# Three-stage block: another VectorE and GpSimd order in the expert stage, and another opening of the last stage with data kept in SBUF

## What was changed

Expert stage: the first shared group's low half comes before the statistics of batch 1; the chain of ranks, places, reach, tiles, lanes and table is spread over groups 7 to 14 (7 to 12 before), with the gates of the tokens at group 13; the next batch's output banks are awaited one by one; GpSimd waits for the second batch's norm before it mixes. Batch 0's rows, the places, the shares and the last stage's constants, with the first context, stay in or are loaded early to buffers that outlive the expert stage. Last stage, batch 0: eight PSUM banks in place of two, energies read from PSUM, statistics tile by tile, softmax scaled on ScalarE, the attention's products undivided; four mixings stay in the opening and twelve go into the first four tiles. Batch 1's attention starts two tiles later (its exponentials likewise, its transposes one).

```diff
+class Kept:
+    EARLY = 9
+        self.x0 = sb("x0", [P, LT, D])
+        self.where = sb("where", [P, 2, TT], U32)
+        self.gate = sb("gate", [P, 2, TT])
+        self.early = sb("early", [P, sum(sizes)])
...
@@ moe_block, sync
-            sp.wait_ge(where_done, 1)
-            sp.dma_start(routes, where_u[:]).then_inc(routes_out, 16)
-            sp.wait_ge(scaled_done, 1)
-            sp.dma_start(scales, scaled[:]).then_inc(routes_out, 16)
             send_x1s(B - 1)
+            sp.wait_ge(split_hi, 2 * len(ORDER))
+            sp.wait_ge(split_lo, 2 * len(ORDER))
+            for dst, src in kept.next_stage(w):
+                sp.dma_start(dst, src).then_inc(kept.early_in, 16)
@@ moe_block, gpsimd
+            pool.wait_ge(xn_done, 2 * LT)
             BEFORE = 4
@@ moe_block, vector
             split(1)
+            shared_lo(0)
             stats_of(1)
...
                 if g == RANK_AFTER + 1:
+                    ranks_of()
+                if g == RANK_AFTER + 2:
                     places()
-                    token_gates()
                 if g in SPLIT_AT:
                     split(SPLIT_AT[g])
-                if g == RANK_AFTER + 2:
+                if g == RANK_AFTER + 3:
                     reach()
-                if g == RANK_AFTER + 3:
+                if g == RANK_AFTER + 4:
                     tile_of()
-                if g == RANK_AFTER + 4:
+                if g == RANK_AFTER + 5:
                     lane_of(0)
+                if g == RANK_AFTER + 6:
                     lane_of(1)
-                if g == RANK_AFTER + 6:
+                if g == RANK_AFTER + 7:
+                    token_gates()
+                if g == RANK_AFTER + 8:
                     table_of()
@@ moe_block, tensor
-                    else:
-                        pe.wait_ge(x1s_done, LT * b)
                     for i in range(LT):
+                        if g:
+                            pe.wait_ge(x1s_done, LT * (b - 1) + i + 1)
...
-                if g == RANK_AFTER + 5:
+                if g == RANK_AFTER + 7:
                     token_table()
@@ ffn_block
+    FIRST_AT = dict(experts=2, norm2=3, qk=3, energy=4, exp=6, xq=6, probT=8, product=10, norm3=11, xT=13)
+    LATER_AT = dict(experts=0, norm2=1, qk=1, energy=2, exp=4, xq=5, probT=7, product=9, norm3=10, xT=12)
+    MIX_UP, MIX_DOWN = {0: (4, 5), 1: (6, 7), 2: (10, 11), 3: (14, 15)}, {1: (8, 9), 2: (12, 13)}
...
+        four = (prep[0], prep[1], bank_g, bank_u)
+        first_use = (bank_g, bank_u, *bank_out, *four, *bank_out, *four, *four)
+        def bank(use, b):
+            return prep[use % 2] if b else first_use[use]
...
@@ ffn_block, gpsimd
-            pool.wait_ge(routes_in, 32)
@@ ffn_block, scalar
             qk_of(0)
-            copy_energy(0, range(LT))
-            mix(0)
+            split(0)
+            exp_of(0)
+            normalise_first()
             copy_xq(0, range(DT))
-            exp_of(0)
             copy_probT(0, range(LT))
-            mix(1)
-            split(0)
-            mix(2)
+            mix(range(LT))
             turn_hi(0, range(DT))
@@ ffn_block, vector
-            add_experts(0)
-            norm_of(0, 0, x2_done, LT)
-            max_of(0, range(LT))
+            for i in range(LT):
+                add_expert(0, i)
+                ins = stats_of(0, x2_done, i + 1, i)
+                if 0 < i < LT - 1:
+                    max_of(0, (i - 1,))
+            variance(ins)
+            max_of(0, (LT - 2, LT - 1))
+            norm_of(0, 0)
+            inverse_first()
+            split(0)
             xq_lo(0, range(DT))
-            normalise(0)
             probT_lo(0, range(LT))
-            mix(0)
-            x3_of(0, (0, 1))
-            mix(1)
-            split(0)
-            x3_of(0, (2, 3))
-            norm_of(1, 0, x3_done, LT)
+            for i in range(LT):
+                x3_of(0, (i,))
+                ins = stats_of(0, x3_done, i + 1, i)
+            variance(ins)
+            norm_of(1, 0)
+            mix(range(LT))
             turn_lo(0, range(DT))
-            mix(2)
...
@@ ffn_block, tensor
             energies(0, range(LT))
-            mix(0)
             turn_x(XQ, 0, 0, range(DT))
             turn_prob(0, range(LT))
-            product(0, (0, 1))
-            mix(1)
-            product(0, (2, 3))
-            mix(2)
+            product(0, range(LT))
+            mix(range(LT))
             turn_x(XT, 1, 0, range(DT))
...
                     if t:
+                        if b == 0:
+                            pe.wait_ge(mix_lo, max(t, LT))
                         tile_down(t - 1, (t - 1) % 2, b, first=t == 1, last=t == FT)
+                    if b == 0:
+                        mix(MIX_DOWN.get(t, ()))
```

More of the change, by code:

```diff
@@ L12 @@
+import itertools
 from contextlib import ExitStack
@@ L785, in _, with __init__, sb, next_stage @@
             sum_of(NS - 1)
-def moe_block(nc, w, x1, x1s, xn_rows, expert_out, routes, scales, w_mix):
+class Kept:
+    EARLY = 9
+    def __init__(self, nc, stack):
+        def sb(name, shape, dt=F32):
+            return stack.enter_context(nc.sbuf_tensor("kept_" + name, shape, dt))
+        self.early_in = stack.enter_context(nc.semaphore("kept_early_in"))
+        self.x0 = sb("x0", [P, LT, D])
+        self.where = sb("where", [P, 2, TT], U32)
+        self.gate = sb("gate", [P, 2, TT])
+        sizes = (CT * L, CT * P, CT * P, P, P, 2, 2)
+        self.early = sb("early", [P, sum(sizes)])
+        ends = list(itertools.accumulate(sizes))
+        parts = [self.early[:, end - size:end] for size, end in zip(sizes, ends)]
+        self.ctxs, self.w_q, self.w_k = (part.rearrange("p (c n) -> p c n", c=CT) for part in parts[:3])
+        self.ident, self.hada, self.b_qk, self.gates = parts[3:]
+    def next_stage(self, w):
+        return ((self.ctxs, w["ctx_t"][0].rearrange("(c p) l -> p c l", p=P)), (self.w_q, w["w_q"]), (self.w_k, w["w_k"]),
+                (self.b_qk[:, 0:1], w["b_q"]), (self.b_qk[:, 1:2], w["b_k"]), (self.ident, w["ident"]), (self.hada, w["hadamard"]),
+                (self.gates[:, 0:1], w["g_xattn"][1:2].partition_broadcast(P)),
+                (self.gates[:, 1:2], w["g_ffn"][1:2].partition_broadcast(P)))
+def moe_block(nc, w, x1, x1s, xn_rows, expert_out, w_mix, kept):
     ORDER = [NE, NE + 1] + list(range(NE))
@@ L835, in moe_block @@
         ones16 = sb("ones16", [P, P], F16)
-        raw_up = sb("raw_up", [P, 2, 2, DT * P])
+        raw_up = [kept.early[:, 0:2 * DT * P].rearrange("p (t q) -> p t q", t=2), sb("raw_up", [P, 2, DT * P])[:]]
         raw_dn = sb("raw_dn", [P, 2, 2, D])
@@ L839, in moe_block @@
         dn = sb("dn", [P, 2, HT, D], F16)
-        xs = sb("xs", [P, B, LT, D])
+        xs_rest = sb("xs_rest", [P, B - 1, LT, D])
+        xs = [kept.x0, *(xs_rest[:, b] for b in range(B - 1))]
         xn = sb("xn", [P, 2, LT, D])
@@ L857, in moe_block @@
         ge = sb("ge", [P, 3, TT])
-        scaled = sb("scaled", [P, 2, TT])
+        scaled = kept.gate
         chosen = sb("chosen", [P, 2, NE, TT])
@@ L872, in moe_block @@
         where = sb("where", [P, 2, TT])
-        where_u = sb("where_u", [P, 2, TT], U32)
+        where_u = kept.where
         passed = sb("passed", [P, RT, NE])
@@ L1248, in members, with ranks_of @@
                 nc.vector.tensor_copy(upto16[:], upto[:]).then_inc(member_done, 1)
-            def places():
+            def ranks_of():
                 dve.wait_ge(rank_done, 1)
@@ L1260, in places @@
                 link(nc.vector.scalar_tensor_tensor(rank[:], over(base[:], 2, [P, NE, TT]), float(P), rank[:], ALU.mult, ALU.add))
+            def places():
                 for k in (0, 1):
@@ L1266, in places @@
                 link(ins)
-                nc.vector.tensor_copy(where_u[:], where[:]).then_inc(where_done, 1)
+                nc.vector.tensor_copy(where_u[:], where[:])
                 link(nc.vector.tensor_tensor(passed[:], over(ends[:], 1, [P, RT, NE]), over(tile_no[:], 2, [P, RT, NE]), ALU.is_le))
@@ L1585, in sem @@
             return stack.enter_context(nc.semaphore("ffn_" + name))
-        ident = sb("ident", [P, P])
-        hada = sb("hada", [P, P])
-        gates = sb("gates", [P, 2])
+        ident, hada, gates, w_q, w_k, b_qk, ctxs = kept.ident, kept.hada, kept.gates, kept.w_q, kept.w_k, kept.b_qk, kept.ctxs
+        where, gate = kept.where, kept.gate
         tanh_g = sb("tanh_g", [P, 2])
@@ L1603, in ffn_block @@
         wo = sb("wo", [P, 2, FT, D], F16)
-        ctxs = sb("ctxs", [P, CT, L])
         qk = sb("qk", [P, 2, L])
-        xs = sb("xs", [P, 2, LT, D])
+        xs = [kept.x0, sb("xs", [P, LT, D])]
         xn = sb("xn", [P, LT, D])
@@ L1684, in read_last @@
                 eng.wait_ge(qk_done, 2 * b + use + 1)
+            elif use < XQ and b == 0:
+                eng.wait_ge(exp_done, use - ENERGY + 1)
             elif use < XQ:
-                eng.wait_ge(energy_done, LT * b + use - ENERGY + 1)
```

(130 more changed lines are left out.)

163 lines of the change are left out of this document (85 added, 78 removed).

## The program it belongs to

```python
# layer 0: x1 = x + tanh(g) * ssm(ctx, norm(x));  x2 = x1 + tanh(g) * moe(norm(x1))
logits = xf @ gate_w                                   # 2048 tokens, 8 experts, 2 chosen
top_logits, top_idx = top_k(logits, 2); top_gates = softmax(top_logits)
routed = sum of gates * (gelu(xf @ w1[e] + b1[e]) @ w2[e] + b2[e])
shared = gelu(xf @ shared_w1 + shared_b1) @ shared_w2 + shared_b2
# layer 1: attention over the context (no values: x is multiplied by the map), then the ffn
query = ctx @ Wq.T + bq; key = ctx @ Wk.T + bk         # 4 batches of 512 x 256
attention = softmax(query @ key.T)
x_m = norm(x2) "bln,bmn->blm" attention                # added to x2 with a gate
# ffn: silu(x @ W1.T) * (x @ W3.T), a Walsh-Hadamard transform over 2048, then @ W2.T
```

## Baseline

| | before |
|---|---|
| median (3 runs) | 1503.19 us (1502.09 to 1511.15) |
| profiled execution | time 1512.36 us, span 1510.5 us |
| busy PE / DVE / ACT / POOL | 84% / 65% / 39% / 38% of the span |
| mean granted TensorE clock | 0.881 |

### One profiled run, no edit

How to read it: one execution, slowest core, us unless ns; L and a number is a source line. 1 busy time by engine, 2 the same in 40 slices (tenths; PEclk the granted TensorE clock), 3 DMA queues, 4 the chain that set the end, 5 groups by cost and what they waited for, 6 DMA issues and landing times. The chain is left out here.

```text
span 1510.5 us, 18612 instructions
## 1 busy us (share of the span) xinstructions
PE 1269.6 (84%) x6433; PEld 698.4 (46%) x6434; DVE 982.7 (65%) x1328; ACT 584.0 (39%) x945; POOL 570.5 (38%) x370
## 2 busy tenths in 40 slices
PE   7786877788667747979998567999999999999998
PEld 3444534545444423435777333444445444544443
DVE  6898999999999957695665456645453435333222
ACT  4556855846766722434444233421121012101000
POOL 0766975985897605626664202000200020000000
PEclk8885985796557967989999878999999999999999
DMA  6001103103010046457654424211400030000000
GB/s 241 4 15 56 56 15 112 56 1 113 1 56 28 0 156 231 131 163 240 192 174 146 178 84 153 70 57 43 125 0 1 0 126 1 0 1 28 1 0 28
DMA packets 47008, 116.53 MB, mean 77 GB/s; under 512 B 6964, under 2 KB 8244, under 8 KB 45656
## 3 DMA queue, kind: packets, MB, share of 16 engines
q1 hardware_dynamic: 38952, 88.57, 16.7%
q0 software_dynamic: 7984, 27.01, 6.3%
HBM read 84.20 MB, written 31.36 MB: 77 GB/s over the span
## 5 line engine op out<-in xcount | busy, mean ns | idle before, releaser
L296 POOL TENSOR_TENSOR s_drive<-s_du,s_b_all 128x1024 f32<-128x1024 f32 x128 | 303.1, 2384 | 135.9 <-DVE s_state L566 97.5
L566 DVE TENSOR_TENSOR_SCAN s_state<-scan_decay,s_drive 128x1024 f32<-128x1024 f32 x128 | 290.6, 2275 | 5.0 <-POOL s_drive L296 2.8
L699 PE MATMUL scan_turned<-s_ident,s_state 128*128 128x128 f32 x1024 | 190.8, 340 | 85.0 <-DVE s_acc L578 66.0
L699 PEld LDWEIGHTS scan_turned<-s_ident,s_state 128*128 128x128 f32 x1024 | 151.3, 176 | 161.7 <-DVE s_state L566 108.8
L436 ACT ACTIVATE scan_decay<-s_delta,s_a_neg 128x511 f32<-128x511 f32 x256 | 165.9, 682 | 135.1 <-DVE s_state L566 134.5
L1958 DVE SCALAR_TENSOR_TENSOR f_hid<-ffn_u,f_sg 128x512 f32<-128x512 f32 x64 | 44.2, 691 | 226.6 <-PE ffn_u L2083 226.6
L2083 PE MATMUL ffn_g<-f_xt,f_wg 128*128 128x512 f16 x768 | 179.4, 384 | 12.4 <-DVE f_hid L1958 11.0
L2092 PE MATMUL ffn_out<-f_wo,f_h 128*128 128x512 f16 x768 | 175.6, 379 | 1.4 <-DVE f_wo L1888 1.4
L2083 PE MATMUL ffn_u<-f_xt,f_wl 128*128 128x512 f16 x768 | 176.2, 379 | 0.0
L578 DVE SCALAR_TENSOR_TENSOR s_acc<-scan_turned,s_c_col,s_acc 128x512 f32<-128x512 f32 x224 | 156.5, 733 | 21.7 <-PE scan_turned L699 19.7
L1838 ACT ACTIVATE f_sg<-ffn_g 128x512 f32<-128x512 f32 x64 | 38.2, 597 | 320.2 <-PE ffn_g L2083 320.2
(11 more groups left out here) (229 smaller groups left out, 1679.3 us busy)
## 6 DMA issues: line engine op xcount, KB each, us to landing
expert_out_scratch<-m_xs SPq DMA_DIRECT2D x39, 256.0 KB, 2.1
s_b_all<-b_rows_scratch SPq DMA_DIRECT2D x4, 2048.0 KB, 7.2
s_b_all<-b_rows_scratch SPq DMA_DIRECT2D x4, 1536.0 KB, 8.0
m_raw_up<-w_up SPq DMA_DIRECT2D x10, 512.0 KB, 5.2
m_raw_dn<-w_down SPq DMA_DIRECT2D x10, 512.0 KB, 6.7
s_xs<-x SPq DMA_DIRECT2D x4, 1024.0 KB, 5.6
x_scratch<-s_xs SPq DMA_DIRECT2D x4, 1024.0 KB, 4.3
m_xs<-x_scratch SPq DMA_DIRECT2D x4, 1024.0 KB, 12.7
```

The lines of the kernel that those rows point to most:

```text
L296: nc.gpsimd.tensor_tensor(drive[:, k % RING], du[:, b % 2, 2 * j:2 * j + 2, :], b_all[:, n, :].unsqueeze(1).broadcast_to([P, 2, L]), ALU.m ...
L566: nc.vector.tensor_tensor_scan(dst, by, add, 0.0, ALU.mult, ALU.add).then_inc(scan_done, 1)
L699: mm = nc.tensor.transpose(dst[:, e * P:(e + 1) * P], src(e), ident[:])
```

## Forecast, written ahead of the run

The last stage's opening was taken as a latency chain, the expert stage as mostly TensorE work. The opening's 18 us less 7 for moved mixings leave 11; 7 from the expert stage make 18: 1485 us, range 1476 to 1496.

## Timing with the edit

The kernel now needs 1.1% less time.

The changed kernel takes 1494.67 us (median, 1482.96 to 1499.2) against 1507.17 us (1502.09 to 1512.17) for the kernel before; the ratio is 0.9891, 95% interval 0.9859 to 0.9923. The profiled execution has a span of 1495.1 us, 15.4 us under the 1510.5 us of before.

A forecast was written before the change was run, and what follows sets the result against it.

The forecast's parts named there:

- the opening: Last stage up to its first gate product: a latency chain, not a load, forecast to end 18 us earlier.
- the moved mixings: First tiles of the last stage: eight of twelve mixings only move there, where TensorE is the limit; 7 us come back.
- the expert stage: First low half before the next statistics saves about 3 us, places after the output sum about 4; together 7 us.
- The gathers' start: Start of the last stage: kept places and shares remove a load, so gathers start about 2.5 us earlier.
- Between rows and products: Last gathered row to first attention product: 25.2 us become 15 through reordered queries, energies, maxima and four banks; 10 saved.
- Products and second norm: Last stage's opening: undivided attention products save about 3 us, statistics per tile about 2.5 before the first gate product.
- The way to a slower end: Mixings wait for ScalarE, VectorE and loads; late token table delays expert tiles' rows: about 1512 us; slower by over 1%: 0.05.

## Afterwards

### Why the prediction came out, and where it missed

**The total.** Forecast were 18 us, to 1485 us, in a range of 1476 to 1496; measured were 1494.67 us, near the upper end. The ratio of 0.9891 is 16.4 us of 1507.17 (1.09%, with an interval that reaches below 1%), the medians differ by 12.5, and the profiled spans by 15.4. That the sum comes so close to the forecast is in part luck. In the profiles the opening gained 19.9 us where 18 were forecast, the moved mixings gave back 2.7 where 7 were forecast, and the expert stage gained nothing where 7 were forecast: two misses in the forecast's favour nearly made up for the one against it.

**The main cause.** It is batch 0's opening in the last stage: from the last expert product to the first gate product 56.29 us pass in place of 76.23. The largest part of it that a run put back by itself is the softmax, now done between VectorE's additions and ahead of the first x transpose. With the softmax put back behind the first normalisation, the opening took 62.09 us (three other profiles with the changed opening gave 55.9 to 56.5) and the gain fell to 0.6% (0.9939, 0.9917 to 0.9962). What undivided products, statistics per tile and kept rows brought is read from timelines alone; no run put these back.

**The gathers' start.** The prediction had them 2.5 us earlier without the load of places and shares. They were 2.3 us earlier, but the first x transpose came only 1.6 us sooner (27.66 us after the last expert product in place of 29.25). The first two gathers' rows are there 7.8 us after the second of them is issued, and VectorE then needs 14.4 us without a gap for additions, statistics, maxima and the normalised rows. So VectorE took over as the limit where the rows had been, with the maxima as part of its work: with the maxima taken later, the transposes came at 25.5 us.

**Between rows and products.** The prediction put the 25.2 us from the last gathered row to the first attention product down to an estimated 15, by queries and energies during the gathers, maxima between the additions and four banks. They became 17.1 (864.0 to 881.13). Counted from the last expert product, the first attention product came 10.9 us earlier (46.67 to 35.76), against 12.5 forecast together with the gathers' start. Of the four banks the share is small: with two, the first gate product came 3.4 us later. Early constants count about as little: with the loads put at the stage's start the products came 2.9 us later, although VectorE then waited for the constants and no longer for the rows.

**Products and second norm.** Forecast were 3 us for undivided products and 2.5 for statistics per tile. The stretch from the first product to the second transposes fell from 23.59 us to 15.75, 7.8 us. One group of mixings no longer lies between the halves (3.4 us), the first 24 products take 5.34 us in place of 7.96 since the granted clock there is 1.00 and not 0.66 (2.6 us), and the second normalisation is 1.8 us shorter. The clock was not in the forecast. Another 1.2 us fell between the second transposes and the first gate product (5.97 to 4.78); with two banks 6.44 passed there.

**The mixings that come back.** Forecast were 7 us for the eight moved mixings, as TensorE is the limit in the first tiles. That premise is right: without all twelve mixings the first 16 tiles took 10.7 us less at a like clock. But against the kernel before they grew by only 2.66 us. Part of the difference is waiting: that kernel waited 0.94, 1.42 and 1.49 us for VectorE in its first three tiles, the changed one 1.41 in its first four. The other part is clock: the first gate products took 2.77 us at a granted clock of 1.00 where they had taken 4.27 at 0.64. This part need not be the change's doing: the same last stage behind the old expert order took 4.06 at 0.67, and there the 16 tiles grew by 4.0 us.

**The expert stage: the step that failed.** The prediction said that taking the first low half early and the places after the output sum would give 7 us together. Nothing of it shows: the stage is 294.69 us long in place of 294.63, and with its old order put back alone 294.34. Five profiles with the changed order give 290.8 to 297.3 us, 294.4 in the mean, so a gain of 7 us is excluded as far as these profiles go, one of two or three is not. Both waits that it wanted to remove were removed. The first down products start 7 us sooner (30.2 us after the stage's start in place of 37.2), but TensorE then waits 7.7 us in the next batch's transposes for VectorE. The wait for the output sums of 7.3 us is gone, and at the end of the shared groups the stage is 4.3 us ahead (144.9 in place of 149.2 us after its start). The token table still comes before the shared groups end, as forecast, but it is 7 us later (140.2 in place of 133.2), so that 4.7 us are left for the first gathers in place of 16. The first routed tiles wait 6.2 us for gathered rows in place of 1.0, and other low halves are awaited for 5.3 us. The mistake was to take each wait by itself. The same VectorE work stands between the shared groups and the first gathers; with the table one group earlier the waits for rows fell to 1.0 us, the waits for VectorE in the shared groups rose to 8.5, and the end came at 295.02. That VectorE's total work fixes this end is argued from these moves, not shown. The waits for rows alone do not fix it: with the old order put back they were 3.9 us, and of the profiles with the changed order the shortest stage (290.8) had 7.0 us of them and one of 296.8 had 4.8. What makes this spread stays open.

**The way to a slower end.** The prediction saw it in the mixings waiting in turn for engines and loads, and in a late table. TensorE ran without a gap through the four tiles with mixings (901.66 to 940.6), so the first part did not come. The second came in small, as waits of 6.2 us in a stage that was no longer than before.

### What to carry to other kernels

Where a stage opens on gathered rows, put the work that does not need them ahead of or between the steps that do, and not behind them: for the softmax this was worth 5.8 of the 19.9 us by which the opening became shorter, although its maxima delayed the rows' chain by 2.1. A wait for a busy engine was not gained here by reordering that engine's work; follow the same work to the next consumer that needs it, and count the wait there. Before a difference of a few microseconds in one stretch is put down to a change, look at the granted clock of that stretch and at other profiles of the same code. Work moved out of a latency chain into a stretch where TensorE is the limit costs its full length there, so put it where that stretch still has holes.

### What the runs showed of the hardware

Some of VectorE's operations stretch beside GpSimd's. The second batch's normalised rows of the expert stage took 5.60 us for four in the kernel before, next to GpSimd's butterfly steps, and 1.91 us where GpSimd was held until they were done; with the old expert order put back, and GpSimd not held, they took 5.60 us again. VectorE's and GpSimd's rows before, and then VectorE's after:

```profile
578.89 5.60 DVE L1213 TENSOR_SCALAR m_xn<-m_xs,m_mv,m_rstd 128x512 f32<-128x512 f32 x4
...
578.75 11.10 POOL L1053 TENSOR_TENSOR m_mix<-m_mix 128x512 f32<-128x512 f32 x8
```

```profile
582.72 1.91 DVE L1240 TENSOR_SCALAR m_xn<-m_xs_rest,m_mv,m_rstd 128x512 f32<-128x512 f32 x4
```

The Trainium skill ("SBUF — State Buffer", section "SBUF: two separate sides") says that GpSimd's instructions and those of VectorE's that run in a 2-port mode or read two inputs from SBUF take a shared port pair by an exclusive lock, for a whole instruction. The trace agrees: beside GpSimd the same four instructions took 3.7 us more, 1.40 us each, about as long as one of GpSimd's (eight in 11.10).

The granted clock of TensorE in the attention's first products was 1.00 (2.4 GHz) after 16 transposes in one piece and a pause of 2.5 us, also where the stretch from the x transposes to these products had been granted only 0.53 with the softmax in it (the last 16 of those transposes ran 3.68 us in one piece). In the kernel before, where two-bank transposes with gaps ran ahead, it was 0.66, a mean of the two levels. The Trainium skill ("TensorE: Matmul & The Clock Gate", section "Part 1: The HAM clock gate (the "warmup" mystery)") has the array at half rate by default and at full rate after sustained work, which agrees with these rows.

The clock of a stretch also differs between profiles of the same instructions: the first gate products of the last stage ran at 1.00 in the changed kernel (2.77 us) and at 0.67 with the expert order put back (4.06 us), behind the same second transposes.

The scan stage, alike in all kernels, ended at 543.2 us in three of the eight profiled executions and between 548.4 and 550.9 in five. That is half of the effect under study. The three shorter ones had a mean granted clock of 0.78 in this stage, the five longer ones 0.77, which fits but does not show the cause.
